# A Mamba and mixture-of-experts kernel: the first sequence's loads in three groups, its elementwise work moved to VectorE, and two activation tables asked for early

**Profiler page.** The page is one execution under the profiler, slowest core; times in us unless marked ns, Lnnn a source line. Parts: engine busy times, 40 slices in busy tenths (PEclk is TensorE's granted clock), DMA queues, the critical chain, the costliest instruction groups (busy, mean ns, idle before and its releaser), DMA issues. The chain is left out here.

```text
span 3728.9 us, 68217 instructions
## 1 busy us (share of the span) xinstructions
PE 3272.0 (88%) x25409; PEld 2291.9 (61%) x25409; DVE 2697.9 (72%) x4195; ACT 2176.1 (58%) x4229; POOL 2761.1 (74%) x1790
## 2 busy tenths in 40 slices
PE   3788888888887999999999999999999999647775
PEld 1344444434434778778877877888778778534553
DVE  4999999999993766776677667666766676696541
ACT  5788888888872555555555555555555555104443
POOL 3777787777772978887888788878887887306776
PEclk8999999999998999999999999999999999888887
DMA  4001001001000000000000000000000000103444
GB/s 128 29 29 34 33 24 38 30 24 39 29 23 18 1 7 7 2 7 7 7 2 7 7 7 1 7 7 7 2 7 7 5 3 7 38 1 70 86 91 71
DMA packets 75448, 88.71 MB, mean 24 GB/s; under 512 B 17568, under 2 KB 56224, under 8 KB 75040
## 3 DMA queue, kind: packets, MB, share of 16 engines
q1 hardware_dynamic: 56736, 69.93, 6.1%
q0 software_dynamic: 18432, 14.95, 2.9%
HBM read 68.34 MB, written 16.52 MB: 23 GB/s over the span
## 5 line engine op out<-in xcount | busy, mean ns | idle before, releaser
L1043 POOL TENSOR_SCALAR b_probs<-b_probs,b_inv 128x512 f32<-128x512 f32 x1024 | 1585.8, 1566 | 364.7 <-DVE b_inv L1200 363.0
L1079 ACT ACTIVATE b_probs<-b_s_ps,b_neg_max 128x512 f32<-128x512 f32 x1024 | 695.4, 694 | 649.4 <-DVE b_neg_max L1195 649.4
L341 POOL TENSOR_TENSOR choice_place<-a_h,a_c_row 128x1024 f32<-128x1024 f32 x256 | 545.8, 2134 | 233.9 <-DVE a_h L688 228.8
L1195 DVE TENSOR_REDUCE b_neg_max<-b_s_ps 128x2 f32<-128x1024 f32 x512 | 602.2, 1217 | 68.0 <-PE b_s_ps L1357 67.9
L783 PE MATMUL a_y_ps<-choice_place,a_ident_f 128*128 128x512 f32 x1024 | 512.8, 624 | 106.6 <-POOL choice_place L341 94.4
L688 DVE TENSOR_TENSOR_SCAN a_h<-key_home,a_drive 128x1024 f32<-128x1024 f32 x256 | 584.6, 2283 | 25.3
L1369 PE MATMUL b_pt_ps<-attention_ident,b_probs 128*128 128x128 f32 x4096 | 558.6, 279 | 13.1 <-POOL b_probs L1043 12.7
L1369 PEld LDWEIGHTS b_pt_ps<-attention_ident,b_probs 128*128 128x128 f32 x4096 | 438.5, 141 | 146.8 <-issue 102.9
L1357 PE MATMUL b_s_ps<-b_k_t,b_q_t 64*128 64x256 f32 x4096 | 513.7, 390 | 1.9 <-ACT b_probs L1079 1.9
L1381 PEld LDWEIGHTS b_o_ps<-b_probs_t,b_v 128*64 128x64 f32 x8192 | 441.9, 137 | 114.9 <-ACT b_probs_t L1086 72.8
L1381 PE MATMUL b_o_ps<-b_probs_t,b_v 128*64 128x128 f32 x8192 | 503.8, 276 | 0.0
(11 more groups left out here) (226 smaller groups left out, 4525.9 us busy)
## 6 DMA issues: line engine op xcount, KB each, us to landing
a_c_row<-a_c_rows SPq DMA_DIRECT2D x64, 512.0 KB, 3.7
c_w<-in_e_w SPq DMA_DIRECT2D x48, 256.0 KB
out<-x_all SPq DMA_DIRECT2D x16, 256.0 KB, 2.3
token_rows<-b_xl SPq DMA_DIRECT2D x16, 256.0 KB, 2.3
c_w<-in_e_w SPq DMA_DIRECT2D x48, 64.0 KB
token_rows<-x_all SPq DMA_DIRECT2D x1, 1536.0 KB, 11.5
c_xg<-token_rows,c_slot_token POOLq DMA_INDIRECT x96, 2.7
out<-c_yw,c_slot_token POOLq DMA_INDIRECT x96
```

Of the source, the lines that this page charges most:

```text
L341: pool.tensor_tensor(hc[:, n % 2, :, :], h[:, n % 4, :, :], c_row[:, n, :].unsqueeze(1).to_broadcast([P, 2, SEQ]), ALU.mult).then_inc(hc_m ...
L1043: pool.tensor_scalar(probs[:, g % 4, h, :], probs[:, g % 4, h, :], inv[:, g % 4, h:h + 1], None, ALU.mult).then_inc(evened, 1)
L1079: ins = act.activation(probs[:, g % 4, h, :], s_ps[:, g % 2, h, :], ACT.Exp, bias=neg_max[:, g % 2, h:h + 1], accum_out=sums[:, g % 2, h:h ...
L1195: dve.tensor_reduce(neg_max[:, g % 2, :], s_ps[:, g % 2, :, :], AX.X, ALU.max, negate=True).then_inc(maxed, 1)
```

**Starting point.**

| | before |
|---|---|
| time, median of 3 runs (lowest to highest) | 3731.76 us (3730.63 to 3734.12) |
| the profiled execution, its own time | 3731.61 us |
| its span in the profile | 3728.9 us |
| busy: TensorE, VectorE, ScalarE, GpSimd | 3272.0, 2697.9, 2176.1, 2761.1 us |
| mean granted clock of TensorE | 0.961 |

**Computes.**

```python
def _L0_attn_ref(x, in_proj_w, out_proj_w, conv_w, conv_b, dt_proj_w, dt_proj_b, x_proj_w, A_log, D_skip):
    xz = x.astype(BF) @ in_proj_w.T
    x_in, z = jnp.split(xz, 2, axis=-1)
    x_conv = _silu(_causal_depthwise_conv(x_in.swapaxes(1, 2), conv_w, conv_b).swapaxes(1, 2))
    proj = x_conv @ x_proj_w.T
    dt_raw, B_ssm, C_ssm = proj[..., :64], proj[..., 64:80], proj[..., 80:]
    delta = jax.nn.softplus(dt_raw @ dt_proj_w.T + dt_proj_b)
    A = -jnp.exp(A_log)
    # scan: h = exp(delta_t A) h + (delta_t u_t) B_t;  y_t = sum(h C_t)
    y = (_ssm_scan(x_conv, delta, A, B_ssm, C_ssm) + x_conv * D_skip) * _silu(z)
    return y @ out_proj_w.T

x = x + _L0_attn_ref(_layernorm(x), ...)
x = x + _L0_ffn_ref(_layernorm(x), ...)      # 8 experts, the best one per token
x = x + _L1_attn_ref(_layernorm(x), ...)     # attention, 16 heads
x = x + _L1_ffn_ref(_layernorm(x), ...)      # 48 experts, tokens chosen by each
```

**Modification.** The loads are issued in another order and signal on four semaphores: the first sequence's x, six small constants, three early weights, the rest. Each engine waits only for the group that it needs. For the first sequence alone, VectorE takes the normalising from GpSimd (one subtract-and-multiply per tile; GpSimd keeps the rstd), and the softplus products, delta and du. ScalarE runs a one-column Sigmoid before the first sequence and a one-column Exp after its `proj_copy`. Relu gets a semaphore of its own and is issued behind Exp and the half term, in every sequence; in the first it follows the logarithm.

```diff
-        loads = [(w_in[:, :, :], cst["w_in"]), (w_out[:, :, :], cst["w_out"]), (w_xp[:, :, :], cst["w_xp"]),
...
+        small_loads = [(ident_b[:, :], cst["ident_b"]), (conv_w[:, :, :], cst["conv_w"]),
+                       (conv_b[:, :], cst["conv_b"]), (dt_b[:, :], cst["dt_b"]), (skip[:, :], cst["skip"]),
+                       (a_log[:, :, :], cst["a_log"])]
+        early_loads = [(w_in[:, :, :], cst["w_in"]), (w_xp[:, :, :], cst["w_xp"]), (w_dt[:, :, :], cst["w_dt"])]
+        late_loads = [(pick_b[:, :, :], cst["pick_b"]), (ident_f[:, :], cst["ident_f"]),
...
-            sp.dma_start(x_all[:, 0:TPB, :], x_dram[:, 0:TPB, :]).then_inc(loaded, 16)
-            for dst, src in loads:
+            sp.dma_start(x_all[:, 0:TPB, :], x_dram[:, 0:TPB, :]).then_inc(x_first, 16)
+            for dst, src in small_loads:
+                sp.dma_start(dst, src).then_inc(small_loaded, 16)
+            for dst, src in early_loads:
+                sp.dma_start(dst, src).then_inc(early_loaded, 16)
+            for dst, src in late_loads:
                 sp.dma_start(dst, src).then_inc(loaded, 16)
             sp.dma_start(x_all[:, TPB:, :], x_dram[:, TPB:, :]).then_inc(x_loaded, 16)
...
             def deltas(s, par):
                 pool.wait_ge(lp_done, s + 1)
-                pool.wait_ge(soft_done, 5 * s + 2)
+                pool.wait_ge(relu_done, s + 1)
...
-            normalise(0)
-            half_series(0)
-            deltas(0, 0)
-            dus(0, 0)
+            pool.wait_ge(norm_sums, 1)
+            pool.tensor_tensor(var_eps[:, :], moments[:, :, 1], eps_t[:, :], ALU.add).then_inc(norm_root, 1)
+            pool.wait_ge(norm_root, 1)
+            pool.tensor_tensor(rstd[:, :], var_eps[:, :], m_half[:, :], ALU.pow).then_inc(norm_root, 2)
             sequence(0, 0, True, False)
...
-            act.wait_ge(loaded, 16 * (NLOAD + 1))
-            act.activation(a_exp[:, :, :], a_log[:, :, :], ACT.Exp).then_inc(prepared, 1)
-            act.wait_ge(prepared, 6)
+            act.wait_ge(small_loaded, 16 * len(small_loads))
+            act.activation(a_exp[:, :, :], a_log[:, :, :], ACT.Exp).then_inc(a_exped, 1)
+            act.wait_ge(prepared, 5)
             act.wait_ge(v_const, 5 + 2 * TAPS)
...
                 act.activation(ex[:, :, :], dt_v[:, :, :], ACT.Abs).then_inc(soft_done, 1)
-                act.activation(dt_raw[:, :, :], dt_v[:, :, :], ACT.Relu).then_inc(soft_done, 1)
-                act.wait_ge(soft_done, 5 * s + 1)
+                act.wait_ge(soft_done, 4 * s + 1)
                 act.activation(ex[:, :, :], ex[:, :, :], ACT.Exp, scale=-1.0).then_inc(soft_done, 1)
 
+            def soft_relu(s):
+                act.activation(dt_raw[:, :, :], dt_v[:, :, :], ACT.Relu).then_inc(relu_done, 1)
...
                             soft_exp(i + 1)
                             soft_half(i + 1)
+                            soft_relu(i + 1)
...
+            act.activation(warm[:, :], eps_t[:, 0:1], ACT.Sigmoid)
             norm_flip(0)
...
             proj_copy(0, 0)
+            act.activation(warm[:, :], eps_t[:, 0:1], ACT.Exp)
             dt_copy(0)
             dt_bias(0)
             soft_exp(0)
             soft_half(0)
             soft_ln(0)
+            soft_relu(0)
...
+            def first_norm():
+                dve.wait_ge(norm_root, 3)
+                for t in range(TPB):
+                    ins = dve.tensor_scalar(xn[:, t, :], x_all[:, t, :], moments[:, t, 0:1], rstd[:, t:t + 1],
+                                            ALU.subtract, ALU.mult)
+                ins.then_inc(normed, 1)
+
+            def first_series():
+                dve.wait_ge(soft_done, 3)
+                dve.tensor_tensor(ser[:, :, :], ser[:, :, :], ex[:, :, :], ALU.mult).then_inc(ser_done, 1)
+
+            def first_delta():
+                dve.wait_ge(lp_done, 1)
+                dve.wait_ge(relu_done, 1)
+                dve.tensor_tensor(delta[:, 0, :, :], dt_raw[:, :, :], lp[:, :, :], ALU.add).then_inc(delta_done, 1)
+                dve.wait_ge(delta_done, 1)
+                dve.tensor_tensor(du[:, 0, :, :], delta[:, 0, :, :], u[:, :, :], ALU.mult).then_inc(du_done, 1)
+
+            dve.wait_ge(x_first, 16)
             sums(0)
+            constants_made()
+            first_norm()
             silu(0)
+            first_series()
             log_part(0)
+            first_delta()
             sequence(0, 0, True, False, False)
...
             norm_turn(0)
+            pe.wait_ge(early_loaded, 16 * len(early_loads))
             x_half(0)
+            pe.wait_ge(v_const, 5 + 2 * TAPS)
             convolve(0)
             z_half(0)
             project(0)
             dt_project(0, 0)
+            pe.wait_ge(loaded, 16 * len(late_loads))
             pick(0, 0, 0)
```

More of the change, by code:

```diff
@@ L116, in mamba_and_experts @@
         m_half = sb("m_half", [P, TPB], F32)
+        warm = sb("warm", [P, 1], F32)
         stats = sb("stats", [P, TPB, 6], F32)
@@ L178, in mamba_and_experts @@
         loaded = sem("loaded")
+        x_first = sem("x_first")
+        small_loaded = sem("small_loaded")
+        early_loaded = sem("early_loaded")
+        a_exped = sem("a_exped")
         x_loaded = sem("x_loaded")
@@ L203, in mamba_and_experts @@
         soft_done = sem("soft_done")
+        relu_done = sem("relu_done")
         ser_done = sem("ser_done")
@@ L237, in mamba_and_experts @@
         x2_done = sem("x2_done")
-        NLOAD = 20
-        loads = [(w_in[:, :, :], cst["w_in"]), (w_out[:, :, :], cst["w_out"]), (w_xp[:, :, :], cst["w_xp"]),
[L241 to L248, removed]
+        small_loads = [(ident_b[:, :], cst["ident_b"]), (conv_w[:, :, :], cst["conv_w"]),
[3 more added lines that the diff above has]
+        late_loads = [(pick_b[:, :, :], cst["pick_b"]), (ident_f[:, :], cst["ident_f"]),
+                      (w_out[:, :, :], cst["w_out"]), (w_gate[:, :], cst["w_gate"]),
+                      (b_gate[:, :], cst["b_gate"].partition_broadcast(P)), (rank8[:, :], cst["rank8"]),
+                      (b2[:, :], cst["b2"]), (pick_e[:, :, :], cst["pick_e"]), (w1[:, :, :], cst["w1"]),
+                      (b1[:, :], cst["b1"]), (w2[:, :, :], cst["w2"])]
         CH = NST // 4
@@ L300, in _ @@
             pool.memset(decay[:, :, 1, 0:1], 0.0).then_inc(prepared, 1)
-            pool.wait_ge(prepared, 6)
+            pool.wait_ge(prepared, 5)
             def normalise(s):
@@ L314, in half_series @@
             def half_series(s):
-                pool.wait_ge(soft_done, 5 * s + 4)
+                pool.wait_ge(soft_done, 4 * s + 3)
                 pool.tensor_tensor(ser[:, :, :], ser[:, :, :], ex[:, :, :], ALU.mult).then_inc(ser_done, 1)
@@ L463, in soft_exp @@
                 act.activation(ex[:, :, :], dt_v[:, :, :], ACT.Abs).then_inc(soft_done, 1)
-                act.activation(dt_raw[:, :, :], dt_v[:, :, :], ACT.Relu).then_inc(soft_done, 1)
-                act.wait_ge(soft_done, 5 * s + 1)
+                act.wait_ge(soft_done, 4 * s + 1)
                 act.activation(ex[:, :, :], ex[:, :, :], ACT.Exp, scale=-1.0).then_inc(soft_done, 1)
+            def soft_relu(s):
+                act.activation(dt_raw[:, :, :], dt_v[:, :, :], ACT.Relu).then_inc(relu_done, 1)
             def soft_half(s):
-                act.wait_ge(soft_done, 5 * s + 3)
+                act.wait_ge(soft_done, 4 * s + 2)
                 wait(act, lp_done, s)
@@ L590, in _, with constants_made @@
         def _(dve):
[L591 to L601, removed]
+            def constants_made():
+                dve.wait_ge(small_loaded, 16 * len(small_loads))
+                dve.tensor_copy(scal[:, 0:8], conv_w[:, :, :].rearrange("p a b -> p (a b)")).then_inc(v_const, 1)
+                dve.tensor_copy(scal[:, 8:10], conv_b[:, :]).then_inc(v_const, 1)
+                dve.tensor_copy(scal[:, 10:12], dt_b[:, :]).then_inc(v_const, 1)
+                dve.tensor_copy(scal[:, 12:14], skip[:, :]).then_inc(v_const, 1)
+                dve.wait_ge(v_const, 4)
+                for k in range(2 * TAPS):
+                    dve.tensor_scalar(conv_d[:, k, :], ident_b[:, :], scal[:, k:k + 1], None,
+                                      ALU.mult).then_inc(v_const, 1)
+                dve.wait_ge(prepared, 5)
+                dve.wait_ge(a_exped, 1)
+                dve.tensor_scalar(a_neg[:, :, :], a_exp[:, :, :], -1.0, None, ALU.mult).then_inc(v_const, 1)
+                dve.wait_ge(v_const, 5 + 2 * TAPS)
             def sums(s):
@@ L622, in log_part @@
                 dve.wait_ge(ser_done, s + 1)
-                dve.wait_ge(soft_done, 5 * s + 5)
+                dve.wait_ge(soft_done, 4 * s + 4)
                 wait(dve, delta_done, s)
@@ L726, in _ @@
         def _(pe):
-            pe.wait_ge(loaded, 16 * (NLOAD + 1))
-            pe.wait_ge(prepared, 6)
-            pe.wait_ge(v_const, 5 + 2 * TAPS)
+            pe.wait_ge(small_loaded, 16 * len(small_loads))
             def norm_turn(s):
```

**After the run.** The kernel now needs 0.59% less time.

The changed kernel takes 3709.18 us (median of 4 runs, 3708.58 to 3712.45) against 3731.72 us, by now a median of 4 runs too: 22.5 us less, a ratio of 0.9941 with a 95% interval of 0.9923 to 0.9958, that is 16 to 29 us. The profiled execution took 3712.45 us, the slowest of the four; its span is 18.3 us shorter than that of the kernel before.

What follows compares the result with a forecast made beforehand. Before the first scan one serial chain, after all loads, bounds the kernel; then VectorE's drive and scan set the pace. Gains 13.7 + 1.3 + 1.9 + 2.3 = 19.2 us off 3731.72 gave 3712.5 us, 3706 to 3719 for 8 in 10.

Steps and rivals of the forecast that it cites:

- What the head loses should come off the end: Before the first scan: time saved there shortens the whole kernel equally, since nothing behind it waits for its own clock.
- The way to the first transpose: From the start to the first transpose: it would start at about 9.2 us in place of 22.92, 13.7 us gained.
- The sigmoid's table hidden: Behind the first transpose, in the first sequence: the sigmoid's table load leaves the chain, 1.28 us gained.
- Relu and Exp's table off the chain: Behind the first transpose: Relu (1.04) and Exp's table load (1.28) leave, less about 0.4 for the preload, 1.9 us gained.
- Delta and du on VectorE: Before the first drive product: VectorE's 4.43 us idle goes, its own delta and du take about 2.0, 2.3 us gained.
- Relu's new place in the later sequences: In the 15 later sequences: ScalarE's work stays the same, so the moved Relu was counted as nothing.
- the 35 us: Strongest way to no gain: Relu delays GpSimd's delta 2.3 us in each of 15 sequences, ending at 3747 us; slower 0.02.

**Why the prediction was right.**

The main cause of the gain is that the chain before the first scan starts and ends earlier: the first drive product moved from 55.17 to 35.03 us, 20.1 us, and the end followed. The kernel went from 3731.7 to 3709.2 us; 3712.5 had been predicted, within 3706 to 3719.

- "What the head loses should come off the end": right. With all loads of the changed kernel put back on one signal, the first drive came 11.8 us later and the span grew by 11.9 us, the time by 13.0. With the loads' new order and signals alone in the old kernel, the drive came 9.7 us earlier and the span shrank by 9.9, the time by 11.0.
- The way to the first transpose, 13.7 us by loads in groups, statistics beside the constants and normalising on VectorE: measured 14.3. The small loads were there 0.4 us earlier than estimated (5.42 us), the constants took 2.0 us in place of 2.4, and normalising with its hand-overs took 1.3 in place of 1.0. The loads alone bring 9.9 of the 14.3. Most of the rest comes from the order (statistics as soon as x lands, GpSimd's rstd while VectorE makes the constants) and not from where the normalising runs: with all of the first sequence's vector work back on GpSimd the transpose moved by 0.4 us only.
- The sigmoid's table hidden, 1.3 us: measured 1.4. From the convolution's copy to the sigmoid 4.61 us became 3.20, and without the two early tables it was 4.61 again.
- Relu and Exp's table off the chain, 1.9 us: measured 2.0. From the copy ahead of the softplus to Exp 5.73 us became 3.49, and 0.3 of that is lost again, because the early load outlasts the matmuls that it runs beside. Without the early tables, but with Relu in its new place, the stretch took 4.79 us: Relu's place is worth 0.9 us of it and the table 1.3.
- Delta and du on VectorE, 2.3 us (4.43 us of idle less about 2.0, which makes rather 2.4): measured 2.4. From the start of `lp`, the larger of the logarithm and the series, to the drive product 5.66 us became 3.24. With all of the first sequence's vector work back on GpSimd the drive came 4.0 us later. Of the 1.6 us beyond the 2.4 the prediction did not have 1.3: constant products that ran slower beside GpSimd (3.08 us in place of 1.39) held up ScalarE. The rest is 0.25 us in the convolution's matmuls, which that edit doesn't touch.
- Relu's new place in the later sequences, counted as nothing: right. With the old place the stretch from first to last scan stayed at 1081.0 us, so the 35 us that it could have cost by holding back GpSimd did not arise.

The sum was 19.2 us and the head gave 20.1: term by term the mechanism held, and the largest difference is 0.6 us, in the way to the first transpose. The 2.4 us between the head's 20.1 and the 22.5 of the medians are not explained and need not be real: the interval reaches from 16 to 29 us, and the stretch behind the last scan differs by up to 7 us between profiled executions (2590 to 2597 us).

**What to carry to other kernels.**

Where a serial prologue feeds a loop that is paced by one engine, read the prologue's chain row by row: here what was taken from it came off the end, and giving each engine only the loads that it needs, smallest and first needed in front, was half of it. The new order without the signals is worth nothing: on one signal it released the engines at 15.6 us, against 15.4 before. Separate signals in the old order were not tried. Then check what the earlier start meets: here the C rows' store ran into the load of the remaining x and landed 4.9 us slower, but the first of the rows that it feeds were there 5.7 us before their first use. A gain of a few microseconds is judged by event times in the trace, since profiled executions differed by up to 7 us behind the edited part. One start time is not enough: the first drive moved by 0.7 us under an edit that doesn't reach it, so compare the stretches between events.

**What the runs showed of the hardware that was not expected.**

- VectorE's eight bf16 constant products (128x128) took 1.39 us in all in the changed kernel, where GpSimd had only a 128x4 product beside them, and 3.08 us with GpSimd's two 128x512 products beside them (1.03 and 1.06 us). The Trainium skill's GPSIMD Engine Reference, section "1. Specifications", says that GpSimd's interfaces to SBUF are shared with VectorE, with contention for some of VectorE's instructions; the trace agrees in that these products are slowed, by 1.69 us, though no run shows by what. Moving work off GpSimd can thus speed up VectorE's other work.
- A store of 16 KB that went out at 22.44 us behind a running load of the remaining x took 6.4 us to land, against 1.5 us when the queue was empty. Three variants issued it at 23.16 to 24.23 us, and there it took 5.4 to 4.6 us: in all four kernels it landed 0.1 to 0.2 us after the rest of x, at 28.6 to 28.8 us.
- The first sequence's eight convolution matmuls took 3.32 us in the changed kernel, 3.45 before and 3.57 to 3.59 in the five variants, while the profile shows a granted clock of 1.00 (2.4 GHz) in each of these stretches. The second sequence's eight took 1.90 us in the changed kernel, with the same granted clock shown. The granted clock thus doesn't account for either difference; the cause is open.
